# First attention's output: scaled and split in PSUM and transposed by DMA, its projection at the end of its step and evicted in the next, last sum in two steps

## The chip, the cores and the metric

The kernel runs on one core of one Trainium2 chip. The metric is the device time of one execution in microseconds. A core has TensorE (matmuls, writing PSUM), VectorE, ScalarE, GpSimd, and SyncE, which here only issues DMAs. Each runs its own instruction stream in program order; they meet through semaphores.

## The reference, cut to what matters

128 sequences of 128 tokens. Rows of a table are gathered, then come two residual blocks: an attention of 16 heads of 64 with a band mask (a query sees itself and the 64 keys before it), and a second attention of 16 heads of 16 followed by two normalised projections and a gelu.

```python
h = weight[x]
h = h + attn(layernorm(h))       # q, k, v: 256 -> 1024, 16 heads of 64, band of 64, then Wo: 1024 -> 256
h = h + ffn(layernorm(h))        # q, k, v: 256 -> 256, 16 heads of 16, softmax, Wo, l2 norm, Wff, l2 norm, gelu
```

## The kernel before, in words

Four sequences (`T = 4`) form a group; there are 32 groups. The loop runs over iterations `it`; in one iteration stages of up to four groups are in work, with distance `d` = -1, 0, 1, 2 from the group's own iteration. An iteration has 8 steps. In step `s` the first attention works on one window (`w` = 0 to 7: one half of the heads of one sequence). The table `AT` gives, for each kind of work, the step (counted on over the following iterations) of each of its pieces: `pv` and `o` of window w in step w + 1, `wo` of sequence t in step 6 + 2t, `x2T` in 8 + 2t, `z` in 12 + 2t, so `wo`, `x2T` and `z` are work of even steps, `qk2`, `v2` and `wf` of odd ones.

Each engine's order is written out by hand. `FIRST` and `SECOND` (lines 62 and 63) hold the order of TensorE's jobs in the first and second part of an even and an odd step. A step of TensorE is: `for_max` (scores for the maximum), the jobs of `FIRST`, `scores` and `scores2` with the subtraction of the maximum, the jobs of `SECOND`, and `less_max2`. Every product of two float32 operands is made of three float16 products of a high and a low half; so after each job ScalarE copies the result out of PSUM as the high half (`taken`), and VectorE writes the low half as the difference (`rest`). Four PSUM banks (`RG`, the ring) are given to the jobs by a planner in the order of `STEADY`; a job waits until the last user of its bank is `done`.

The parts that the change and the prediction touch:

- `pv` multiplies the exponentials of a window with `v` and leaves sums of each head's row in an extra column. VectorE takes their reciprocal (L635) and writes the scaled result as float32 into `o_f` (L637). TensorE transposes `o_f` (job `o`, L791), ScalarE and VectorE take the halves `oT_hi` and `oT_lo` (L497, L625). `wo` multiplies `oT` of both halves of the heads with the projection's weights.
- The result of `wo` is evicted in its own step: `h` = product + `res1` (L645), then the statistics of the second layernorm on VectorE, the power on GpSimd (L414), `x2` on ScalarE (L544), which TensorE transposes (`x2T`) in the even step after.
- VectorE's order in a step: maximum of the first scores (L693), the low halves of the first part, `sums` (sum of the second attention's exponentials L671; in even steps also the reciprocal and `v2n`, L676 and L681), the eviction of `wo`, the maximum of the second scores (L708), the low halves of the second part. `z` on TensorE waits for `v2n`.
- GpSimd's order in a step: mask and split of the window of the step before (L377, L382, L388, L391), which `pv` of this step needs, then gathers or small work. In step 4 it waits for `done["wo"]` of the whole group before, and gathers `res1` (L443). In step 5 it adds `h3` to `y` (L450).
- SyncE's queue: the indices, the transposing DMA of `qk2` (L319) in odd steps, in step 5 the store of the output and the copy of `h2` to `h3`.

## Time and profile before

| | |
|---|---|
| time of three runs, median (lowest to highest) | 3055.16 us (3054.36 to 3055.97) |
| the profiled execution's own time | 3054.31 us |
| its span | 3052.6 us |
| TensorE busy (matmuls) | 2912.2 us, 95% |
| VectorE busy | 2325.7 us, 76% |
| ScalarE busy | 1816.6 us, 60% |
| GpSimd busy | 1945.0 us, 64% |
| DMA queue of SyncE, share of 16 engines | 16.3% |
| mean granted clock of TensorE | 0.99 |

Busy time leaves out issuing, waiting and semaphore work. Matmuls are pipelined: the duration of one overlaps the next, so the time that a job takes is read from one job's start to the next job's start. The chain that ended last covers only the last stretch of the program and is of no use here; the steady loop is read from waits and from the timeline.

### The profile page before, as it was taken

How to read it: one execution, taken by the hardware profiler on the slowest of the kernel's cores; microseconds unless marked ns; L12 is line 12 of the kernel's file. 1: busy time of each engine (PE TensorE's matmuls, PEld its weight loads, DVE VectorE, ACT ScalarE, POOL GpSimd, SP SyncE). 2: the span in 40 equal slices, each digit the busy share in tenths (PEclk: the TensorE clock that was granted, in tenths of full speed). 3: DMA queues.
4: the chain of work that ended last, by engine and by line, in shares of the span. 5: the costliest groups of instructions: out<-in, count | busy, mean ns of one | idle time of the engine just before them, and what ended most of it. 6: DMA issues, size and time to landing. Idle time of an engine off the chain costs nothing. (4 is left out here: it accounts for less than half of the span.)

```text
span 3052.6 us, 90439 instructions
## 1 busy us (share of the span) xinstructions
PE 2912.2 (95%) x37582; PEld 1873.7 (61%) x37582; DVE 2325.7 (76%) x3949; ACT 1816.6 (60%) x3340; POOL 1945.0 (64%) x2105
## 2 busy tenths in 40 slices
PE   3999999999999999999999999999999999999985
PEld 1566666666666666666666666666666666666652
DVE  2677877778878778877778778777877777777774
ACT  2456656666656666656666655666655666655654
POOL 2666666666666666666666666666666666666661
PEclk8999999999999999999999999999999999999997
DMA  2022122222122222122221122222212222222212
GB/s 86 9 47 52 33 54 50 50 50 50 36 50 50 50 50 50 38 49 50 50 50 50 36 50 50 52 48 50 42 45 50 57 45 48 43 43 50 50 43 49
DMA packets 315992, 145.68 MB, mean 48 GB/s; under 512 B 283841, under 2 KB 302530, under 8 KB 315586
## 3 DMA queue, kind: packets, MB, share of 16 engines
q1 hardware_dynamic: 303298, 106.34, 16.3%
q0 software_dynamic: 12288, 33.57, 3.8%
q8 instruction: 299, 4.90, 0.6%
q14 instruction: 107, 0.88, 0.1%
HBM read 39.20 MB, written 16.78 MB: 18 GB/s over the span
## 5 line engine op out<-in xcount | busy, mean ns | idle before, releaser
L391 POOL TENSOR_TENSOR e_lo<-e_f,e_hi 128x1024 f16<-128x1024 f32 x256 | 545.4, 2130 | 22.0
L559 ACT ACTIVATE e_f<-scores 128x1024 f32<-128x1024 f32 x256 | 262.9, 1027 | 283.8 <-PE scores L843 269.9
L490 ACT ACTIVATE q_hi<-ring,bias_qk 128x512 f16<-128x512 f32 x256 | 176.1, 688 | 387.8 <-PE ring L727 387.8
L727 PE MATMUL ring<-xT_hi,w_hi 128*128 128x512 f16 x1024 | 389.6, 380 | 4.1 <-DVE k_lo L615 1.6
L727 PE MATMUL ring<-xT_lo,w_hi 128*128 128x512 f16 x1024 | 389.6, 380 | 0.0
L727 PE MATMUL ring<-xT_hi,w_lo 128*128 128x512 f16 x1024 | 389.6, 380 | 0.0
L377 POOL TENSOR_SCALAR_AFFINE_SELECT e_f<-e_f 128x1024 f32<-128x1024 f32 x256 | 282.0, 1102 | 159.3 <-ACT e_f L559 158.7
L615 DVE SCALAR_TENSOR_TENSOR q_lo<-ring,bias_qk,q_hi 128x512 f16<-128x512 f32 x256 | 191.9, 750 | 160.9 <-ACT q_hi L490 158.6
L708 DVE TENSOR_REDUCE neg_max<-scores 128x8 bf16<-128x1024 f32 x256 | 312.5, 1221 | 2.6 <-PE scores L871 1.9
L671 DVE TENSOR_REDUCE sum<-f 128x8 f32<-128x1024 f32 x256 | 309.5, 1209 | 4.8 <-ACT f L524 4.8
L693 DVE TENSOR_REDUCE neg_max<-scores 128x8 bf16<-128x1024 f32 x256 | 310.8, 1214 | 0.5 <-PE scores L835 0.5
L388 POOL CAST e_hi<-e_f 128x1024 f16<-128x1024 f32 x256 | 265.5, 1037 | 50.4 <-POOL e_f L382 50.4
L727 PE MATMUL ring<-wo_hi,oT_hi 128*128 128x256 f16 x1024 | 279.1, 273 | 0.9 <-DVE oT_lo L625 0.9
L727 PE MATMUL ring<-wo_hi,oT_lo 128*128 128x256 f16 x1024 | 279.1, 273 | 0.0
L727 PE MATMUL ring<-wo_lo,oT_hi 128*128 128x256 f16 x1024 | 279.1, 273 | 0.0
L414 POOL TENSOR_TENSOR rstd<-rstd,pow_half 128x1 f32<-128x1 f32 x128 | 72.1, 563 | 321.7 <-DVE rstd L653 321.7
L524 ACT ACTIVATE f<-scores 128x1024 f32<-128x1024 f32 x256 | 263.1, 1028 | 10.7 <-issue 5.4
L490 ACT ACTIVATE k_hi<-ring,bias_qk 128x512 f16<-128x512 f32 x256 | 176.0, 687 | 141.3 <-PE ring L727 141.3
L615 DVE SCALAR_TENSOR_TENSOR k_lo<-ring,bias_qk,k_hi 128x512 f16<-128x512 f32 x256 | 192.2, 751 | 88.0 <-ACT k_hi L490 87.7
L620 DVE TENSOR_TENSOR v_lo<-ring,v_hi 128x512 f16<-128x512 f32 x256 | 177.0, 692 | 103.1 <-ACT v_hi L493 103.1
L727 PE MATMUL ring<-v_hi,e_hi 128*128 128x66 f16 x2048 | 216.2, 195 | 32.8 <-issue 32.6
L493 ACT ACTIVATE v_hi<-ring 128x512 f16<-128x512 f32 x256 | 152.9, 597 | 155.8 <-PE ring L727 155.8
(149 smaller groups left out, 8560.7 us busy)
## 6 DMA issues: line engine op xcount, KB each, us to landing
h<-h SPq DMA_DIRECT2D x32, 512.0 KB, 3.5
out_dram<-y SPq DMA_DIRECT2D x32, 512.0 KB, 2.8
rows<-in_L_tok_weight_dram,idx POOLq DMA_INDIRECT x128
res<-in_L_tok_weight_dram,idx POOLq DMA_INDIRECT x128, 2.8
qk2T<-qk SPq DMA_TRANSPOSE x128, 4.3
q_hi<-in_L_attn_Wq_dram SPq DMA_DIRECT2D x1, 1024.0 KB
q_lo<-in_L_attn_Wk_dram SPq DMA_DIRECT2D x1, 1024.0 KB
k_hi<-in_L_attn_Wv_dram SPq DMA_DIRECT2D x1, 1024.0 KB
```

The costliest lines, as they stand in the source:

```text
L377: nc.gpsimd.affine_select(out=ef, in_=ef, compare_op=ALU.is_ge, fill=0.0, base=0, pattern=[[0, 2 * C4], [1, P]], channel_multiplier=-1).th ...
L388: nc.gpsimd.tensor_copy(e_hi[:, w % 2].rearrange("p b c n -> p (b c n)"), e_f[:, w % 2].rearrange("p b c n -> p (b c n)")).then_inc(e_h, 1)
L391: nc.gpsimd.tensor_tensor(e_lo[:, w % 2].rearrange("p b c n -> p (b c n)"), e_f[:, w % 2].rearrange("p b c n -> p (b c n)"), e_hi[:, w % 2 ...
L490: nc.scalar.activation(hi[:, n], b, ACT.Identity, bias=bias_qk[:, w, n:n + 1]).then_inc(high[kind], 1)
L524: nc.scalar.activation(f[:, t % 2, c].rearrange("p (b m) n -> p b (m n)", b=2), EF[:], ACT.Exp, scale=SCALE2).then_inc(f_exp, 2)
L559: nc.scalar.activation(e_f[:, w % 2].rearrange("p b c n -> p b (c n)"), AB[:], ACT.Exp, scale=SCALE1).then_inc(e_exp, 1)
L615: nc.vector.scalar_tensor_tensor(out=lo[:, n], in0=b, scalar=bias_qk[:, w, n:n + 1], in1=hi[:, n], op0=ALU.add, op1=ALU.subtract).then_inc ...
L620: nc.vector.tensor_tensor(v_lo[:, t, hs, 0:HD], b.rearrange("p (h d) -> p h d", d=HD), v_hi[:, t, hs, 0:HD], ALU.subtract).then_inc(done[k ...
L671: nc.vector.tensor_reduce(out=sum2[:, t % 2, c * 8:(c + 1) * 8], in_=f[:, t % 2, c], op=ALU.add, axis=AX.X).then_inc(f_sum, 1)
L693: nc.vector.tensor_reduce(out=neg_max[:, w % 2], in_=AB[:].rearrange("p b (c n) -> p b c n", c=C4), op=ALU.max, axis=AX.X, negate=True).th ...
L708: nc.vector.tensor_reduce(out=neg_max2[:, v % 2], in_=EF[:].rearrange("p b (c n) -> p b c n", c=4), op=ALU.max, axis=AX.X, negate=True).th ...
L727: ins = MM(dst, x, w, start=n == 0, stop=n == 3 * len(a) - 1, skip_group_check=True)
```

## The change

TensorE no longer transposes the first attention's output. VectorE scales it in place in PSUM, ScalarE and VectorE write `o_hi` and `o_lo` (float16, not transposed), and SyncE's queue issues two transposing DMAs per window into `oT_hi` and `oT_lo`. The banks of `pv` count as done only when `o_lo` is written. VectorE's `max2` moves between the scaling and `o_lo`. `wo` becomes the last job of the second part of its step, and is evicted in the next one: `rest` behind the first maximum, the power on GpSimd, and `x2` as ScalarE's last work of that step. The last sum on GpSimd is made in two halves, in steps 5 and 6, and the output's store and the copy to `h3` move from step 5 to step 6. Job `o` has no bank any more, so the planner gives other banks to the others.

The diff, with context and three small hunks (semaphore declarations) left out:

```diff
@@ -59,8 +59,8 @@
...
     PER = {kind: len(x) for kind, x in AT.items()}
-    FIRST = [["x2T", "k", "wo"], ["qk2", "k", "xT", "wf"]]
-    SECOND = [["z", "pv", "q", "v", "o"], ["v2", "pv", "q", "v", "o"]]
+    FIRST = [["x2T", "k"], ["qk2", "k", "xT", "wf"]]
+    SECOND = [["z", "pv", "o", "q", "v", "wo"], ["v2", "pv", "o", "q", "v"]]
...
@@ -77,7 +77,11 @@
...
-    STEADY = [job for s in range(STEPS) for part in range(2) for job in jobs(s, SPAN, part)]
+    def banked(s, live, part):
...
+        return [job for job in jobs(s, live, part) if job[0] != "o"]
...
+    STEADY = [job for s in range(STEPS) for part in range(2) for job in banked(s, SPAN, part)]
...
@@ -94,7 +98,7 @@
...
         runs = [(now - i, k, dd, m) for i in (1, 0) for s in range(STEPS) for part in range(2)
-                for k, dd, m in jobs(s, live_in(now - i), part)]
+                for k, dd, m in banked(s, live_in(now - i), part)]
...
@@ -158,7 +162,8 @@
...
         rsum = sb("rsum", [P, 2, 4], F32)
-        o_f = sb("o_f", [P, 2, 4, HD], F32)
+        o_hi = sb("o_hi", [P, 2, 4, HD], F16)
+        o_lo = sb("o_lo", [P, 2, 4, HD], F16)
...
@@ -277,6 +284,12 @@
...
+        def values(w):
...
+            b = BANK["pv", 2 * w]
+            pv = RG[:, b:b + 2, 0:4 * VW].rearrange("p b (g d) -> p b g d", d=VW)
+            return pv[:, :, :, 0:HD], pv[:, :, :, HD]
...
@@ -318,15 +331,27 @@
...
                                                qk2[:, 0:2 * H * HALF]).then_inc(qk2_in[t % 2], 16)
-                    if s == 5 and 2 in live:
-                        ge(sp, out_sum, count(it, 1, 2, 1))
+                    for d, w in before(s, live, "sm"):
...
+                        e, t = w // T, w % T
+                        cs = slice(e * C4, (e + 1) * C4)
+                        sp.wait_ge(done["pv"], count(it, 2 * W, d, 2 * w + 2))
+                        sp.sem_inc(sp_past, 1)
+                        ge(sp, made["wo"], count(it, T, d, t + 1 - T))
+                        sp.sem_inc(sp_past, 1)
+                        sp.dma_start_transpose(oT_hi[:, t, cs], o_hi[:].rearrange("p a g d -> p (a g d)")
+                                               ).then_inc(oT_in[t], 16)
+                        sp.dma_start_transpose(oT_lo[:, t, cs], o_lo[:].rearrange("p a g d -> p (a g d)")
+                                               ).then_inc(oT_in[t], 16)
+                    if s == 6 and 2 in live:
+                        ge(sp, out_sum, count(it, 2, 2, 2))
...
                         sp.dma_start(out_q[:, bass.ds(it * T - 2 * T, T), :], y[:]).then_inc(stored, 16)
-                    if s == 5 and 1 in live:
+                    if s == 6 and 1 in live:
...
                         sp.sem_inc(sp_past, 1)
-                        ge(sp, out_sum, count(it, 1, 1, 0))
+                        ge(sp, out_sum, count(it, 2, 1, 0))
...
@@ -409,7 +434,7 @@
...
                         sh.then_inc(ln1_sh, 1)
-                    for d, t in at("wo", s, live):
+                    for d, t in before(s, live, "wo"):
...
@@ -443,11 +468,12 @@
...
                                 in_offset=bass.IndirectOffsetOnAxis(ap=idx2[:, t:t + 1], axis=0)).then_inc(gathered2, 16)
-                    if s == 5 and 2 in live:
+                    if s in (5, 6) and 2 in live:
+                        some = slice(2 * (s - 5), 2 * (s - 4))
...
                         pool.sem_inc(pool_past, 1)
-                        nc.gpsimd.tensor_tensor(y[:], y[:], h3[:], ALU.add).then_inc(out_sum, 1)
+                        nc.gpsimd.tensor_tensor(y[:, some], y[:, some], h3[:, some], ALU.add).then_inc(out_sum, 1)
...
@@ -473,6 +499,13 @@
...
             def taken(it, kind, d, n):
+                if kind == "o":
+                    e, t = n // T, n % T
+                    act.wait_ge(o_f, count(it, W, d, n + 1))
...
+                    ge(act, oT_in[(t - 1) % T], 64 * (it - d) + 32 * (e + (t > 0)))
+                    nc.scalar.activation(o_hi[:], values(n)[0], ACT.Copy).then_inc(high[kind], 1)
+                    return
...
@@ -492,10 +525,6 @@
...
                                          ACT.Copy).then_inc(high[kind], 1)
-                elif kind == "o":
-                    e, t = n // T, n % T
-                    nc.scalar.activation(oT_hi[:, t, e * C4:(e + 1) * C4].rearrange("p c n -> p (c n)"), b,
-                                         ACT.Copy).then_inc(high[kind], 1)
...
@@ -536,13 +565,7 @@
...
                     for kind, d, n in jobs(s, live, 0):
-                        if kind != "wo":
-                            taken(it, kind, d, n)
-                    for d, t in before(s, live, "wo"):
-                        act.wait_ge(ln2_sh, count(it, T, d, t + 1))
-                        ge(act, made["x2T"], count(it, T, d, t - 1))
-                        nc.scalar.activation(x2[:, t % 2], h2[:, t], ACT.Identity, scale=rstd[:, 1, t:t + 1],
-                                             bias=shift[:, 1, t:t + 1]).then_inc(x2_ok, 1)
+                        taken(it, kind, d, n)
...
@@ -559,8 +582,13 @@
...
                     for kind, d, n in jobs(s, live, 1):
-                        if kind != "pv":
+                        if kind not in ("pv", "wo"):
                             taken(it, kind, d, n)
+                    for d, t in before(s, live, "wo"):
+                        act.wait_ge(ln2_sh, count(it, T, d, t + 1))
+                        ge(act, made["x2T"], count(it, T, d, t - 1))
+                        nc.scalar.activation(x2[:, t % 2], h2[:, t], ACT.Identity, scale=rstd[:, 1, t:t + 1],
+                                             bias=shift[:, 1, t:t + 1]).then_inc(x2_ok, 1)
...
@@ -589,13 +617,9 @@
...
-            def pair(w):
...
-                return RG[:, BANK["pv", 2 * w]:BANK["pv", 2 * w] + 2]
...
-                b = RG[:, BANK[kind, n]]
+                b = RG[:, BANK[kind, n]] if kind != "o" else None
...
@@ -620,22 +644,18 @@
...
                 elif kind == "o":
-                    e, t = n // T, n % T
-                    cs = slice(e * C4, (e + 1) * C4)
-                    nc.vector.tensor_tensor(oT_lo[:, t, cs].rearrange("p c n -> p (c n)"), b,
-                                            oT_hi[:, t, cs].rearrange("p c n -> p (c n)"),
-                                            ALU.subtract).then_inc(done[kind], 1)
+                    nc.vector.tensor_tensor(o_lo[:], values(n)[0], o_hi[:], ALU.subtract).then_inc(done["pv"], 2)
...
                         return
-                    pv = pair(n // 2)[:, :, 0:4 * VW].rearrange("p b (g d) -> p b g d", d=VW)
-                    nc.vector.reciprocal(rsum[:], pv[:, :, :, HD]).then_inc(o_r, 1)
+                    pv, total = values(n // 2)
+                    nc.vector.reciprocal(rsum[:], total).then_inc(o_r, 1)
                     dve.wait_ge(o_r, count(it, W, d, n // 2 + 1))
-                    nc.vector.tensor_tensor(o_f[:], pv[:, :, :, 0:HD], rsum[:].unsqueeze(3).broadcast_to([P, 2, 4, HD]),
-                                            ALU.mult).then_inc(done[kind], 2)
+                    nc.vector.tensor_tensor(pv, pv, rsum[:].unsqueeze(3).broadcast_to([P, 2, 4, HD]),
+                                            ALU.mult).then_inc(o_f, 1)
...
@@ -652,6 +672,12 @@
...
+            def max2(it, d, v):
+                dve.wait_ge(s2_ps, count(it, W, d, v + 1))
+                ge(dve, s2_less, count(it, W, d, v - 1))
+                nc.vector.tensor_reduce(out=neg_max2[:, v % 2], in_=EF[:].rearrange("p b (c n) -> p b c n", c=4),
+                                        op=ALU.max, axis=AX.X, negate=True).then_inc(m2_ok, 1)
...
@@ -692,23 +718,24 @@
...
                                                 op=ALU.max, axis=AX.X, negate=True).then_inc(m_neg, 1)
+                    for d, n in before(s, live, "wo"):
+                        rest(it, "wo", d, n)
                     for kind, d, n in jobs(s, live, 0):
                         if kind in ("x2T", "qk2", "k", "xT"):
                             rest(it, kind, d, n)
                     for d, v in before(s, live, "s2"):
                         sums(it, d, v)
-                    for kind, d, n in jobs(s, live, 0):
-                        if kind == "wo":
-                            rest(it, kind, d, n)
...
                         first_norm(it)
-                    for d, v in at("s2", s, live):
-                        dve.wait_ge(s2_ps, count(it, W, d, v + 1))
-                        ge(dve, s2_less, count(it, W, d, v - 1))
-                        nc.vector.tensor_reduce(out=neg_max2[:, v % 2], in_=EF[:].rearrange("p b (c n) -> p b c n", c=4),
-                                                op=ALU.max, axis=AX.X, negate=True).then_inc(m2_ok, 1)
+                    if not at("o", s, live):
+                        for d, v in at("s2", s, live):
+                            max2(it, d, v)
                     for kind, d, n in jobs(s, live, 1):
-                        if kind != "v2":
+                        if kind == "o":
...
+                            for dd, v in at("s2", s, live):
+                                max2(it, dd, v)
+                        if kind not in ("v2", "wo"):
                             rest(it, kind, d, n)
...
@@ -784,13 +811,8 @@
...
                         ins = product(b[:, j * VW:(j + 1) * VW], [(e_hi[ex], e_lo[ex])], [(v_hi[:, t, h], v_lo[:, t, h])])
-                elif kind == "o":
-                    pe.wait_ge(done["pv"], count(it, 2 * W, d, 2 * n + 2))
-                    of = o_f[:].rearrange("p a g d -> p (a g d)")
-                    for c in range(C4):
-                        ins = TR(b[:, c * P:(c + 1) * P], of[:, c * P:(c + 1) * P], ident[:])
                 elif kind == "wo":
-                    pe.wait_ge(done["o"], count(it, W, d, T + n + 1))
+                    pe.wait_ge(oT_in[n], 64 * (it - d + 1))
...
@@ -885,7 +907,7 @@
...
                         for_max(it, d, w)
-                    for kind, d, n in jobs(s, live, 0):
+                    for kind, d, n in banked(s, live, 0):
...
@@ -904,7 +926,7 @@
...
                         ins.then_inc(st_ps, 1)
-                    for kind, d, n in jobs(s, live, 1):
+                    for kind, d, n in banked(s, live, 1):
...
```

## Rows read from the trace of the kernel before

**Rows 1.** Waits of TensorE, 170 to 2925 us: total us, times, longest us.
```profile
PE ring L727 <- issue: 29.5, 30, 2.6
PE ring L791 <- DVE o_f L637: 6.4, 29, 0.6
```

**Rows 2.** Windows, one iteration: us; busy us (count) by engine; PEclk, DMA share, GB/s.
```profile
560.00:651.30 91.30, 90.24 (x1179) 58.31 (x1178) 72.21 (x123) 56.60 (x106) 60.61 (x66) 1.00 0.22 48
```

**Rows 3.** Timeline of TensorE, an odd step and the next one's start: start, us.
```profile
1500.27 0.39 PE L830 MATMUL scores<-ident_h,band 64*128 64x256 bf16 x4
...
1506.75 0.19 PE L727 MATMUL ring<-v_hi,e_hi 128*128 128x66 f16 x1
...
1507.48 0.38 PE L727 MATMUL ring<-xT_hi,w_hi 128*128 128x512 f16 x1
...
1510.07 0.60 PE L791 MATMUL ring<-ident,o_f 128*128 128x128 f32 x4
1510.51 0.60 PE L879 MATMUL scores<-neg_max,ident_b 128*128 128x512 bf16 x2
1511.04 0.39 PE L830 MATMUL scores<-ident_h,band 64*128 64x256 bf16 x4
...
1511.59 0.44 PE L799 MATMUL ring<-ident,x 128*128 128x128 f32 x2
```

**Rows 4.** The same in the even step behind it: `wo`, rest of the scores, `z`.
```profile
1513.15 0.27 PE L727 MATMUL ring<-wo_hi,oT_hi 128*128 128x256 f16 x1
...
1515.87 0.29 PE L843 MATMUL scores<-ident_b,neg_max 64*128 64x64 bf16 x8
...
1517.14 1.08 PE L812 MATMUL ring<-f,v2n 128*32 128x128 f32 x32
```

**Rows 5.** Timeline of VectorE and ScalarE in the same two steps.
```profile
1507.75 0.21 DVE L635 RECIPROCAL rsum<-ring 128x8 f32<-128x8 f32 x1 [0.41 <-PE ring L727]
1508.07 0.69 DVE L637 TENSOR_TENSOR o_f<-ring,rsum 128x512 f32<-128x512 f32 x1
...
1510.27 0.60 ACT L493 ACTIVATE v_hi<-ring 128x512 f16<-128x512 f32 x1 [0.61 <-PE ring L727]
1510.77 0.59 ACT L497 ACTIVATE oT_hi<-ring 128x512 f16<-128x512 f32 x1
...
1512.11 1.21 DVE L693 TENSOR_REDUCE neg_max<-scores 128x8 bf16<-128x1024 f32 x1
...
1516.27 0.49 DVE L681 TENSOR_TENSOR v2n<-v,rsum 128x128 f32<-128x128 f32 x2
```

**Rows 6.** Timeline of GpSimd and TensorE, steps 4 and 5: gathers, mask, `pv`.
```profile
1565.21 1.12 POOL L443 DMA_INDIRECT res<-in_L_tok_weight_dram,idx  x1 [0.49 <-issue]
...
1570.11 1.11 POOL L377 TENSOR_SCALAR_AFFINE_SELECT e_f<-e_f 128x1024 f32<-128x1024 f32 x1
...
1575.89 0.19 PE L727 MATMUL ring<-v_hi,e_hi 128*128 128x66 f16 x1 [1.14 <-issue]
```

**Rows 7.** Groups by line: count, busy us, mean ns, idle before.
```profile
L544 ACT ACTIVATE x<-h,shift,rstd 128x256 f32<-128x256 f32 x128 | 77.6, 606 | 0.0
L645 DVE SCALAR_TENSOR_TENSOR h<-ring,res 128x256 f32<-128x256 f32 x128 | 53.5, 418 | 3.6 <-PE ring L727 3.4
L554 ACT ACT_TABLE_LOAD x32 | 41.1, 1283 | 0.6
```

**Rows 8.** Timeline of TensorE behind two longer pauses.
```profile
1300.80 0.19 PE L727 MATMUL ring<-v_hi,e_hi 128*128 128x66 f16 x1 [2.61 <-issue]
...
2932.92 0.43 PE L791 MATMUL ring<-ident,o_f 128*128 128x128 f32 x1 [1.92 <-DVE o_f L637]
```

**Rows 9.** Windows of 1 us just behind these pauses (columns as in rows 2).
```profile
1302.00:1303.00 1.00, 1.00 (x4) 0.38 (x3) 0.85 (x2) 0.00 (x0) 1.00 (x2) 0.50 0.00 0
...
2933.00:2934.00 1.00, 1.00 (x5) 0.88 (x6) 0.00 (x0) 0.00 (x0) 0.95 (x1) 0.50 0.41 123
```

**Rows 10.** DMA issues of the page: count, us from issue to landing.
```profile
qk2T<-qk SPq DMA_TRANSPOSE x128, 4.3
```

More of the change, by code:

```diff
@@ L245, in tower_kernel @@
         o_r = sem("o_r")
+        o_f = sem("o_f")
+        oT_in = [sem(f"oT_in{t}") for t in range(T)]
         qk2_in = [sem(f"qk2_in{b}") for b in range(2)]
@@ L254, in tower_kernel @@
         v2n_ok = sem("v2n_ok")
-        made = {kind: sem(f"made_{kind}") for kind in AT if kind not in ("sm", "s2", "res1")}
+        made = {kind: sem(f"made_{kind}") for kind in AT if kind not in ("sm", "s2", "res1", "o")}
         high = {kind: sem(f"high_{kind}") for kind in ("x2T", "qk2", "k", "q", "v", "o", "z", "xT")}
```

## The prediction

> **What bounds the kernel now.** I read three views in this order. First the waits of TensorE between 170 and 2925 us, which is the steady part: in 2755 us it waited 29.5 us in 30 pauses for the first matmul of `pv`, and 6.4 us for `o_f` [rows 1]. Then the busy time over one iteration of the loop: TensorE 90.24 of 91.30 us, VectorE 72.21 us, GpSimd 60.61 us, at the full clock [rows 2]. So TensorE's own work sets the time, and every other engine is hidden behind it by the order in which TensorE's jobs are queued. The third view is the timeline of an odd and an even step (8 steps to an iteration), from which I take how much cover each hidden chain has. That cover is what this change moves about, so the prediction is a walk through two steps in the new order, each job at its duration of before.
>
> In the odd step (7 in the trace shown) TensorE starts `for_max` at 1500.27, `pv` at 1506.75, `q` at 1507.48, the transposes of `o` at 1510.07, `less_max2` at 1510.51, and the next step at 1511.04 [rows 3]. In the even step `x2T` starts at 1511.59, `wo` (behind `k`) at 1513.15, the rest of the scores at 1515.87 and `z` at 1517.14 [rows 3, 4].
>
> **Part 1: the transposes of `o` leave TensorE.** They take 1510.07 to 1510.51, 0.44 us in each of 256 windows: 113 us less. With them go the waits for `o_f`, 6 us [rows 1]. VectorE and ScalarE keep their counts: scaling, high half and low half, as before, only the halves are written before the turn. The scaling now writes PSUM. No row shows VectorE writing PSUM; its reads of PSUM into SBUF take 0.69 us at this size [rows 5]. I take 0.69, with bounds of 0.1 us less and 0.35 us more.
>
> **Part 2: the turn by DMA.** Each window issues two transposes of 128 KB on SyncE's queue, besides one of 512 KB for `qk2` in every second step, which lands in 4.3 us [rows 10]. So I bound a new one by nothing and 4.3 us, and take 2. They have long cover: the next `o_hi` on ScalarE, which waits for them, is a step (10 us or more) later, and `wo` is a step and more behind its last window. On SyncE's queue they stand ahead of the `out` store and of the copy to `h3`; the latter moves from step 5 to step 6 and behind the wait for step 6's low half. `wo`'s eviction in step 7 waits for `h3`. I get it some 0 to 3 us late for VectorE; most of that has cover, 0.5 us an iteration is left, 32 x 0.5 = 16 us.
>
> The Trainium skill (VectorE: DVE Perf Modes, The three transpose paths) gives 1309 ns for a 128x128 tile by DMA against 390 ns on TensorE, and advises TensorE where PSUM is acceptable. An estimate from that page is 8 x 1.3 = 10.5 us a window, which is about the step that covers it; the sum would then stay as it is. The row of `qk2T` puts 16 such tiles into 4.3 us.
>
> **Part 3: `wo` moves behind `q` and `v` in the even step.** This is the dear part. `z` needs `v2n`, and VectorE gets to `v2n` only by way of `k_lo`, which waits for `k`. From the end of `k` (1513.15) to the end of `v2n` (1516.27 + 0.49 = 1516.76) it takes 3.61 us, and 0.1 us for the signal [rows 4, 5]. Today TensorE fills that with `wo` (2.72 us) and the rest of the scores, 1515.87 to 1517.14, 1.27 us: a slack of 0.3 us. Without `wo` there are only the 1.27 us. TensorE pauses 3.71 - 1.27 = 2.44 us in each of 128 even steps: 312 us. The wo matmuls themselves cost the same at their new place and fill no pause there.
>
> **Part 4: the ring's banks are held longer.** `wo` takes the first bank of its own step's `pv`, so TensorE waits for `o_lo`. From the end of `pv`: the reciprocal starts at 0.27, the scaling at 0.59 [rows 3, 5], it takes 0.69, then `max2` 1.21 (now queued between scaling and `o_lo` so that `o_hi` has time), `o_lo` 0.69, less 0.1 for each of two overlaps as the pair of ScalarE evictions shows (0.50 apart at 0.60 each), and 0.1 for the signal: 3.1 us. TensorE has `q` and `v` between, 1507.48 to 1510.07, 2.59 us. Pause 0.5 us x 128 = 64 us. In the odd step the same chain ends with `max2` at 2.5 us, and `less_max2` comes at 2.59: covered, by 0.1 us. In step 1 the first norm delays that by some 0.5 us, 13 us in all.
>
> **Part 5: `x2` moves behind `v_hi` on ScalarE.** From `v`'s end: 0.20 to `v_hi`, 0.50 to `x2`, 0.61 for it, 0.1: 1.41 us [rows 5, 7]. TensorE comes to `x2T` 1511.59 - 1510.51 = 1.08 us after `v`. Pause 0.33 us x 128 = 42 us. Behind `max2` and `o_lo` VectorE is also late with `q_lo` and `v_lo`, which the window with the new half (steps 0 and 4) and bank 0 (step 0) wait for: 0.4 us more in 64 steps, 26 us. In step 4 ScalarE loads a table twice around gelu, 1.28 us each [rows 7], now without `wo` as cover; between 0 and 2.6 us late for `zT_hi`, by which VectorE's chain of Part 4 starts later. I take 1.2 us x 32 = 38 us.
>
> **Part 6: a wait that the change leaves where it is.** In step 4 GpSimd waits for the eviction of all four `wo` of the group before (its `ge` on `done["wo"]`), then issues the gathers for `res1`, and only then masks and splits the window of step 4, which `pv` of step 5 reads. The last of these evictions moves into step 5, behind `max`. Walk through step 5: `max` from 0.65 us at 1.21 [rows 5], `h` 0.42 [rows 7], so 2.2 us; 0.5 us to the first gather; 1565.21 to 1570.11, 4.9 us, for four gathers; 1570.11 to 1575.89, 5.8 us, to `pv` [rows 6]. `pv` starts at 13.4 us. TensorE is there at 1506.75 - 1500.27 = 6.5 us [rows 3]. The pause is 6.9 us; today's is 1.14 to 1.3 us [rows 6]. 5.7 us x 31 iterations = 177 us. The trace of before holds this mechanism in small: once the second gather was issued late, and TensorE's pause at `pv` grew to 2.61 us [rows 8]. What is queued behind the waiting GpSimd instruction is all its work for the next step; ScalarE's `x2` and TensorE's `x2T` follow later than that and have cover inside the long pause.
>
> **Part 7: the clock.** After that pause of 2.61 us the granted clock was 0.50 of full, which is 1.2 of 2.4 GHz; after one of 1.92 us near the end too [rows 8, 9]. In both, the lower level was granted for some 3.4 us, as neighbouring windows show, in which TensorE does 1.7 us of work: 1.7 us lost. After the 1.14 us pauses the clock stayed. A pause of 6.9 us should always do it: 31 x 1.7 = 53 us. The pauses of 2.44 us ahead of `z` lie in the range of the two that did it. A fall costs 1.7 us less the 0.5 us of Part 4 that it hides, 1.2 x 128 = 154 us if it comes each time. I take four in ten, 61 us.
>
> The Trainium skill (TensorE: Matmul & The Clock Gate, Part 1) lets idleness gate the clock to half and sustained work release it. By that rule the pauses of this change are paid a second time, and it is the ground for the third rival.
>
> **The sum**, against the profiled execution (3054.3 us, span 3052.6; the median of three runs is 3055.2, so nothing is to be added): -113 - 6 + 16 + 312 + 64 + 13 + 42 + 26 + 38 + 177 = +569. With the clock 53 + 61: +683. 3054 + 683 = 3737, I say **3740 us**, slower by 22%.
>
> **The rivals.**
> 1. TensorE stays the bound. 3054 - 119 = 2935 us. For it speaks 98.8% busy TensorE and that most waits on this page are cheap. It needs `v2n` within 1.27 us of `k`'s end instead of 3.6, and GpSimd's chain not held by `done["wo"]`. VectorE's instructions between are in program order, all with their own durations; I see no way. 4%, which also takes in that something unseen hides the pauses. This is the case on the other side; it decides at `z`: the sum of all pauses added would have to be under 0.46 us a step.
> 2. The clock falls only behind the long pause: 3054 + 569 + 53 = 3676 us. 15%.
> 3. It falls behind every pause ahead of `z`: 3676 + 154 = 3830 us. 14%.
> 4. GpSimd is not held in step 4: 3740 - 177 - 53 = 3510 us. Only if the counts mean something else than I read; 2%.
> 5. The transposes are slow, so that `o_hi` or `h3` wait for them. If a window's two take 1 us more than the step that covers them, that is 256 us on top, 4000 us. The 4.3 us for 512 KB speak against it. 4%.
> 6. The change doesn't do what it says, in that the scaled values in PSUM are reused without the banks being held: then Part 4's pauses are absent, 3740 - 64. That lies in my range and has no chance of its own.
>
> **How the numbers follow.** The forecast, pauses as summed with the clock falling in part of the steps, has 61%. The range from 3600 to 3870 takes in rivals 2 and 3, and the bounds of the scaling (0.35 us more would be 45 us in the even steps and 32 us in the odd ones); it leaves out rivals 1, 4 and 5, 10%, and some 8% of the forecast's own chance, for sums that are off by more. About 0.2% is what a measurement of this kernel can tell from no change. Slower by more: 95%; within it: 1%; faster: 4%.
>
> **What the profile after would show.** TensorE busy under 85% of the span; `L812` waiting for `v2n` some 2.4 us in each even step; a pause of about 7 us ahead of `pv` once per iteration with `res1`'s gathers just before; `wo` waiting for `o_lo` 0.5 us; granted clock at 0.5 behind the long pause. An iteration would take about 112 us instead of 91.3. I am wrong if `z` starts without a pause, which would mean that I misread the order on VectorE, or if GpSimd's gathers stay in step 4.

## The result and the profile after

The changed kernel takes 3788.99 us (median of 4 runs, 3787.4 to 3794.02), the kernel before 3055.51 us: a ratio of 1.240, 95% interval 1.2385 to 1.2422. The profiled execution took 3789.06 us with a span of 3787.3 us, 734.8 us more than that of before. The forecast was 3740 us.

The page, first the span and the busy time by engine, then two rows of DMA issues (count, us from issue to landing):

```profile
span 3787.3 us, 89478 instructions
...
PE 3050.4 (81%) x36558; PEld 1874.5 (49%) x36558; DVE 2362.4 (62%) x3949; ACT 1854.7 (49%) x3340; POOL 1951.5 (52%) x2137
...
oT_hi<-o_hi SPq DMA_TRANSPOSE x256, 2.4
oT_lo<-o_lo SPq DMA_TRANSPOSE x256, 2.5
```

TensorE lost its 113 us of transposes and is nevertheless busy 138 us longer (2912.2 before). Its idle time went from 140 to 737 us. Two different losses, then: pauses, and the same matmuls taking longer. The waits say who caused the pauses (total us, times, longest us, over the whole span):

```profile
PE ring L834 <- DVE v2n L707: 332.2, 128, 3.3
PE ring L754 <- issue: 219.0, 35, 8.5
PE scores L852 <- DVE q_lo L639: 33.3, 64, 0.7
PE ring L821 <- ACT x L590: 29.6, 61, 1.1
PE ring L754 <- DVE o_lo L647: 25.0, 50, 2.8
```

L834 is `z` (L812 before), L754 every matmul into the ring (L727), L852 the first scores, L821 `x2T`. The same view of the kernel before, also over its whole span, where the waits for `v2n` all lie near the end:

```profile
PE ring L727 <- issue: 32.6, 33, 2.6
PE ring L791 <- DVE o_f L637: 14.4, 34, 1.9
...
PE ring L812 <- DVE v2n L681: 8.0, 6, 3.3
```

The other loss is seen in windows: one whole iteration, then a microsecond around a `z` and one behind the long pause (columns as in [rows 2]).

```profile
1844.78:1958.71 113.93, 94.17 (x1133) 57.89 (x1132) 73.01 (x123) 56.80 (x104) 60.75 (x66) 0.91 0.26 57
...
1862.00:1863.00 1.00, 1.00 (x21) 0.62 (x14) 0.00 (x0) 0.00 (x0) 0.69 (x2) 0.50 0.09 20
...
1937.00:1940.00 3.00, 2.32 (x27) 1.75 (x28) 0.70 (x2) 0.00 (x0) 2.90 (x5) 0.50 0.00 0
```

An iteration takes 113.93 us, where it took 91.30 [rows 2]. Its matmuls took 90.24 us there; less 3.5 us for `o` that is 86.7, and now it is 94.17: 7.5 us an iteration, 231 us in 31, are matmuls at a granted clock of 0.50, the 1.2 GHz level. From 150 to 3750 us the clock falls 129 times, and half of the busy time at the lower level, the part lost, is 241 us. Of these falls 31 begin in the long pause of step 5 and reach past it into `pv` (71 us lost), and 93 begin at or behind one of the 125 pauses ahead of `z` in that stretch (158 us lost); the other 5 lie near the end. In the iteration shown all four `z` have one. The `z` just before it, at 1835.77, has none, though the pause was 2.82 us:

```profile
1836.00:1839.00 3.00, 3.00 (x63) 2.01 (x55) 1.59 (x4) 0.61 (x2) 2.72 (x3) 1.00 0.00 0
```

The timeline shows the pauses themselves, first TensorE, VectorE and GpSimd around two `z`, then GpSimd and TensorE in steps 4 and 5 (start, us, idle before in brackets):

```profile
1858.61 0.75 DVE L639 SCALAR_TENSOR_TENSOR k_lo<-ring,bias_qk,k_hi 128x512 f16<-128x512 f32 x1 [0.87 <-ACT k_hi L523]
...
1859.28 1.21 DVE L697 TENSOR_REDUCE sum<-f 128x8 f32<-128x1024 f32 x1
1860.52 0.25 DVE L702 RECIPROCAL rsum<-sum 128x16 f32<-128x16 f32 x1
1860.81 0.49 DVE L707 TENSOR_TENSOR v2n<-v,rsum 128x128 f32<-128x128 f32 x2
...
1886.88 1.09 POOL L402 TENSOR_SCALAR_AFFINE_SELECT e_f<-e_f 128x1024 f32<-128x1024 f32 x1
...
1887.03 1.28 DVE L707 TENSOR_TENSOR v2n<-v,rsum 128x128 f32<-128x128 f32 x2
...
1888.46 1.29 PE L834 MATMUL ring<-f,v2n 128*32 128x128 f32 x32 [3.11 <-DVE v2n L707]
...
1924.28 0.39 PE L852 MATMUL scores<-ident_h,band 64*128 64x256 bf16 x4
...
1927.31 1.12 POOL L468 DMA_INDIRECT res<-in_L_tok_weight_dram,idx  x1 [13.87 <-issue]
...
1932.21 1.10 POOL L402 TENSOR_SCALAR_AFFINE_SELECT e_f<-e_f 128x1024 f32<-128x1024 f32 x1
...
1935.46 2.12 POOL L416 TENSOR_TENSOR e_lo<-e_f,e_hi 128x1024 f16<-128x1024 f32 x1
...
1937.68 0.22 PE L754 MATMUL ring<-v_hi,e_hi 128*128 128x66 f16 x1 [6.76 <-issue]
```

VectorE goes from `k_lo` to `sum`, reciprocal and `v2n` in the order that the prediction walked, and TensorE stands meanwhile. GpSimd is idle for 13.87 us, from step 4 into step 5, which TensorE begins at 1924.28. It gathers at 1927.31, masks at 1932.21, and `pv` starts at 1937.68, behind the end of GpSimd's `e_lo`; TensorE has then waited 6.76 us. The second `v2n` took 1.28 us where the first took 0.49; I come back to it.

### The profile page after: what moved, and what is told of

Read it like the earlier page. It is cut to its first block and busy times, and to the rows that moved or that the text cites. A ratio compares the mean times of both kernels' runs of the same rounds, so it can differ in the third digit from the quotient of the medians.

```text
span 3787.3 us, 89478 instructions
## 1 busy us (share of the span) xinstructions
PE 3050.4 (81%) x36558; PEld 1874.5 (49%) x36558; DVE 2362.4 (62%) x3949; ACT 1854.7 (49%) x3340; POOL 1951.5 (52%) x2137
## 5 line engine op out<-in xcount | busy, mean ns | idle before, releaser
L507 ACT ACTIVATE o_hi<-ring 128x512 f16<-128x512 f32 x256 | 152.9, 597 | 647.7 <-DVE ring L657 647.7
L754 PE MATMUL ring<-v_hi,e_hi 128*128 128x66 f16 x2048 | 278.8, 216 | 224.1 <-issue 219.0
L834 PE MATMUL ring<-f,v2n 128*32 128x128 f32 x4096 | 178.6, 327 | 332.2 <-DVE v2n L707 332.2
L754 PE MATMUL ring<-xT_hi,w_hi 128*128 128x512 f16 x1024 | 431.5, 421 | 3.8 <-DVE k_lo L639 1.6
L754 PE MATMUL ring<-xT_lo,w_hi 128*128 128x512 f16 x1024 | 426.9, 417 | 0.0
L553 ACT ACTIVATE f<-scores 128x1024 f32<-128x1024 f32 x256 | 260.6, 1018 | 332.2 <-PE scores L901 257.6
L754 PE MATMUL ring<-xT_hi,w_lo 128*128 128x512 f16 x1024 | 421.4, 411 | 0.0
L468 POOL DMA_INDIRECT res<-in_L_tok_weight_dram,idx x128 | 126.9, 991 | 473.0 <-issue 472.7
L754 PEld LDWEIGHTS ring<-v_hi,e_hi 128*128 128x128 f16 x2048 | 222.7, 111 | 273.2 <-issue 263.1
L834 PEld LDWEIGHTS ring<-f,v2n 128*32 128x32 f32 x4096 | 136.1, 128 | 344.9 <-issue 344.9
L754 PE MATMUL ring<-wo_hi,oT_hi 128*128 128x256 f16 x1024 | 283.6, 277 | 25.6 <-DVE o_lo L647 25.0
L655 DVE RECIPROCAL rsum<-ring 128x8 f32<-128x8 f32 x256 | 52.7, 206 | 384.4 <-PE ring L754 383.0
L754 PE MATMUL ring<-wo_lo,oT_hi 128*128 128x256 f16 x1024 | 283.0, 276 | 0.0
L754 PE MATMUL ring<-wo_hi,oT_lo 128*128 128x256 f16 x1024 | 282.8, 276 | 0.0
```

The source lines that it names most:

```text
L468: nc.gpsimd.indirect_dma_start(out=res1[:, t, :], out_offset=None, in_=table[:, :], in_offset=bass.IndirectOffsetOnAxis(ap=idx2[:, t:t + 1 ...
L507: nc.scalar.activation(o_hi[:], values(n)[0], ACT.Copy).then_inc(high[kind], 1)
L553: nc.scalar.activation(f[:, t % 2, c].rearrange("p (b m) n -> p b (m n)", b=2), EF[:], ACT.Exp, scale=SCALE2).then_inc(f_exp, 2)
L754: ins = MM(dst, x, w, start=n == 0, stop=n == 3 * len(a) - 1, skip_group_check=True)
L834: ins = MM(b[2 * DH2 * a:2 * DH2 * (a + 1), c * P:(c + 1) * P], v2n[:, n % 2, 8 * c + 2 * a + e].rearrange("p e d -> p (e d)"), f[:, n % 2 ...
```

## The experiments

All variants but the last four start from the changed kernel and change nothing else; ratios are to the kernel before on the same chip. The theory: TensorE's order decides the time, by the pauses in which it waits for `v2n` and for GpSimd's chain, and each pause long enough is paid again in clock. The rivals: a pause that is taken away turns up as another wait; the clock costs little; the DMA transposes are the trouble.

**1. The gathers of `res1` one step later.** GpSimd then waits for nothing before it masks.

```diff
-          "res1": [5 + t for t in range(T)],
+          "res1": [6 + t for t in range(T)],
-                    if s == 4 and 0 in live:
+                    if s == 5 and 0 in live:
```

> The changed kernel, but GpSimd issues the gathers of res1 in step 5 behind its mask and split instead of in step 4 (res1's sums one step later too). Theory (GpSimd held in step 4 by the eviction of wo that moved into step 5): the pause of some 6.8 us ahead of pv in step 5 goes, and the low clock behind it: 3789 - 31 x 6.8 - 31 x 1.35 = 3536 us, 3500 to 3580. Rival (pv waits in step 5 for something else, the half sum of y or the gathers' own length): the pause stays or comes back a step later, 3740 to 3789 us.

Measured 3557.93 us, ratio 1.165 (1.161 to 1.168): 231 us less. Waits of TensorE, 150 to 3450 us:

```profile
PE ring L834 <- DVE v2n L707: 355.2, 121, 5.3
...
PE ring L754 <- issue: 4.8, 4, 2.3
```

The long pause is gone, `z`'s is not. What held `pv` was GpSimd's wait on `done["wo"]` with the four gathers behind it; the edit moves both behind the mask, so it also takes away the short pause of before. By difference the pair costs 231 us, where I had 177 + 53. That they agree so well is luck. Between the two traces TensorE's wait for `pv` fell by 203 us (208.1 to 4.8 in the steady part) and the time lost to the clock by 65 us (241 to 176), but `z`'s wait rose from 319 to 355 us. GpSimd now works on `e_lo` while VectorE makes `v2n`: 57 of these pairs took 1.77 us on average. The last section comes back to this.

**2. `z` behind `q`.** It gives `v2n` cover by `pv` and `q`.

```diff
-    SECOND = [["z", "pv", "o", "q", "v", "wo"], ["v2", "pv", "o", "q", "v"]]
+    SECOND = [["pv", "o", "q", "z", "v", "wo"], ["v2", "pv", "o", "q", "v"]]
```

> The changed kernel, but z is behind q in the second part of the even step instead of ahead of pv; wo stays last. Theory (z waits for v2n because wo no longer stands ahead of it): the pause of 2.6 us falls to about 0.35, the clock no longer falls there (1.6 us), and 0.5 us comes back as wo's wait for o_lo: 128 x 3.35 = 429 us less, 3360 us, 3310 to 3410. Rival (the clock is not the pauses' doing): only the pause goes, 128 x 1.8 = 230 us less, 3560 us. Second rival (the pause only moves to another wait of VectorE's chain): 3700 to 3789 us.

Measured 3619.85 us, ratio 1.185 (1.182 to 1.188): 169 us less, two fifths of the 429 us that the theory gave, and outside the ranges of both rivals too. Waits of TensorE, 150 to 3500 us, and one row of its timeline:

```profile
PE ring L754 <- issue: 277.3, 91, 8.5
PE ring L754 <- DVE o_lo L647: 185.3, 123, 2.5
...
PE ring L834 <- DVE v2n L707: 27.4, 62, 0.7
```

```profile
1760.70 0.39 PE L754 MATMUL ring<-w_hi,xT_hi 128*128 128x512 f16 x1 [1.40 <-DVE o_lo L647]
```

The wait for `v2n` fell from 319 to 27 us in the steady part, as meant. But `v` (the matmuls at 1760.70) now gets a bank of this step's `pv`, and that bank counts as done only with `o_lo`; and `pv`, which comes earlier, waits for `e_lo`. Over the whole span 294 us of waits for `v2n` went, and 228 us came back, 167 for `o_lo` and 61 ahead of `pv`. So for the pause the rival of the moved wait holds for the most part. The larger share of the gain is clock: 70 falls in the whole span instead of 132, and 146 us lost to them instead of 250.

**3. TensorE kept busy ahead of `z`.** 18 idle matmuls of 256 columns into an unused part of the bank, before the wait for `v2n`. The work and its order stay; only the clock can differ.

```diff
+                    for _ in range(18):
+                        MM(b[:, D:2 * D], w2_hi[:, 0, 0, 0:P], w2_hi[:, 1, 0], start=True, stop=True,
+                           skip_group_check=True)
```

> The changed kernel with 18 idle matmuls of 256 columns (18 x 0.113 = 2.03 us) ahead of z's wait for v2n, into columns of z's bank that nobody reads: the pause shrinks to about 0.5 us though z starts no earlier. Theory (TensorE works at half clock behind each pause ahead of z, which costs 1.6 us, of which 0.5 us hides wo's wait for o_lo): 128 x 1.1 = 141 us less, 3650 us, 3610 to 3690, with the granted clock at 1.00 behind z. Rival (the low clock lies in the waits and costs nothing): 3780 to 3800 us.

Measured 3692.94 us, ratio 1.209 (1.205 to 1.212): 96 us less with more work. A window just behind a `z`, and waits of TensorE, 150 to 3550 us:

```profile
1708.60:1709.60 1.00, 1.00 (x30) 0.88 (x27) 0.42 (x1) 0.38 (x1) 0.69 (x2) 1.00 0.40 102
```

```profile
PE ring L754 <- issue: 207.7, 32, 8.5
PE ring L837 <- DVE v2n L707: 57.9, 120, 1.1
PE ring L754 <- DVE o_lo L647: 54.0, 121, 1.1
```

The clock stays at 1.00 behind `z`. Over the steady part it falls 35 times instead of 129, and the busy time lost to it sinks from 241 to 80 us. Of these 161 us only 96 reach the end: the wait for `o_lo` grew from 25 to 54 us, since `q` and `v` at full speed cover less of it, and in 5 steps the idle matmuls hold `z` beyond `v2n`. Where the rest went stays open. So the clock is a loss by itself, 96 us for 94 falls, 1.0 us net for each.

**4. Both moves, 1 and 2.**

> gather_step5 and z_behind_q together in one kernel. Theory (the long pause of step 5 and the waits of the even step are separate terms): the two savings add, 3789 - 231 - 169 = 3389 us, 3350 to 3430; what is left over the kernel before is wo's wait for o_lo and pv's for e_lo. Rival (z_behind_q's new waits ahead of pv are GpSimd's lateness from the gathers too, and go with them): 3389 less up to 60 us, 3330 us. Second rival (the terms hide each other): above 3480 us.

Measured 3411.44 us, ratio 1.116 (1.114 to 1.119). Waits of TensorE, 150 to 3000 us:

```profile
PE ring L754 <- issue: 139.3, 83, 4.3
PE ring L754 <- DVE o_lo L647: 128.8, 84, 2.5
```

The gains add up within 22 us (231 + 169 = 400, against 378), so the two moves are nearly independent. With both made, a tenth is still lost: to the waits for `o_lo` and `e_lo`, and to the clock, which still falls 61 times from 150 to 3300 us (106 us lost).

**5. `wo` back in its old place**, with its eviction, its statistics on GpSimd, the whole last sum and the copy to `h3` in step 5. The DMA transposes, the scaling in PSUM, the place of `max2` and that of `x2` stay.

```diff
-    FIRST = [["x2T", "k"], ["qk2", "k", "xT", "wf"]]
-    SECOND = [["z", "pv", "o", "q", "v", "wo"], ["v2", "pv", "o", "q", "v"]]
+    FIRST = [["x2T", "k", "wo"], ["qk2", "k", "xT", "wf"]]
+    SECOND = [["z", "pv", "o", "q", "v"], ["v2", "pv", "o", "q", "v"]]
```

With `wo` alone moved back, and the half sums, the store and the copy left where the change put them, the engines wait for one another and the kernel never ends; so all of it went back together, and no run tells these parts of the move apart.

> The changed kernel with the move of wo undone: wo in the first part of its step, evicted there, the last sum, the store and h3's copy in step 5. The DMA transposes, the scaling in PSUM, max2's place and x2 at the end of ScalarE's step stay. Theory (the transposes free 0.44 us a window, the move of wo costs everything else): pauses ahead of z and pv are as before; left are x2T's wait (42 us), late q_lo and v_lo (26), wo of sequence 0 waiting for its DMA (1.3 us x 32 = 42), small ones (29): 3055 - 119 + 139 = 3075 us, 3020 to 3100. Rival (the transposes' gain comes in full): 2936 to 2960 us. Second rival (the DMA transposes or the scaling in PSUM are the cost): above 3300 us.

Measured 3057.76 us, ratio 1.0006 (0.9996 to 1.0015): no difference from before, and 731 us less than the change. Waits of TensorE, 150 to 3000 us:

```profile
PE ring L754 <- DMA oT_lo<-o_lo: 41.8, 31, 2.4
PE scores L901 <- DVE neg_max L679: 31.3, 43, 2.8
PE scores L852 <- DVE q_lo L639: 28.4, 61, 0.7
PE ring L754 <- issue: 26.5, 35, 2.4
PE ring L821 <- ACT x L590: 11.1, 38, 0.7
```

`z` no longer waits. The whole loss hangs on the move of `wo` and what moved with it; the turn by DMA is harmless. Nor is it a gain in this form: the 119 us that TensorE saves come back as 113 us of small waits, for the DMA once an iteration, for `max2`, `q_lo` and `x2` (the first three rows and the last).

**6 to 9. Keeping the saved 119 us.** From 5, `wo` moved to the head of the second part, ahead of `z` (so it still covers `v2n`, and `oT_lo` has half a step more), `x2` back ahead of `v_hi`, `max2` back ahead of the scaling. The four differ in step 5 alone. `tuned`: gathers in step 5, the sum in step 5, the output's store and the copy to `h3` ahead of the transposes.

```diff
-    SECOND = [["z", "pv", "o", "q", "v", "wo"], ["v2", "pv", "o", "q", "v"]]
+    SECOND = [["wo", "z", "pv", "o", "q", "v"], ["v2", "pv", "o", "q", "v"]]
```

> A version made from the theory: DMA transposes and scaling in PSUM as changed, but wo as the first job of the second part (behind the scores, ahead of z, so that it covers v2n's chain and its own DMA), evicted in its own step, max2 and x2 at their old places, the gathers of res1 behind the mask and split in step 5, the last sum whole in step 5 and the store and h3's copy ahead of the transposes on SyncE's queue. Theory: all pauses go, the transposes' 119 us and the 29 us ahead of pv are gained, 23 us of late low halves lost: 2930 us, 2910 to 2980. Rival (VectorE, whose chain o_hi, o_lo is longer than the old one, becomes late for max and holds TensorE): 3000 to 3060 us.

Measured 3122.78 us, ratio 1.023 (1.020 to 1.025): slower than before, and outside the ranges of theory and rival. A wait of TensorE, 150 to 3000 us, and the timeline of step 5:

```profile
PE ring L746 <- DMA oT_lo<-o_lo: 99.2, 29, 5.0
```

```profile
1885.56 2.37 POOL L475 TENSOR_TENSOR y<-y,h 128x1024 f32<-128x1024 f32 x1
...
1888.03 0.39 SPq L337 DMA_DIRECT2D out_dram<-y  x1
1888.61 0.48 SPq L344 DMA_DIRECT2D h<-h  x1
1889.27 1.81 SPq L353 DMA_TRANSPOSE oT_hi<-o_hi  x1
1891.13 1.26 SPq L355 DMA_TRANSPOSE oT_lo<-o_lo  x1
...
1893.80 0.27 PE L746 MATMUL ring<-wo_hi,oT_hi 128*128 128x256 f16 x1 [2.80 <-DMA oT_lo<-o_lo]
```

SyncE waits for GpSimd's sum (until 1887.93) before it issues the store, and the transposes stand behind that in its queue. `wo` of the next step pays for it.

`tuned_gather4` is `tuned` with the gathers in step 4:

```diff
-                    if s == 5 and 0 in live:
+                    if s == 4 and 0 in live:
```

> The tuned version with the gathers back in step 4. Theory (TensorE comes to pv of step 5 0.4 to 0.8 us earlier than before while GpSimd's chain is as before): the pause ahead of pv grows from 1.1 to about 1.8 us, 32 x 1.8 = 58 us more than the tuned version, and the clock may fall in some: 2990 us, 2960 to 3040. Rival (the chain starts earlier with all else): within 10 us of the tuned version.

Measured 3104.17 us, ratio 1.016 (1.014 to 1.018): 19 us less than `tuned`, where I had expected 58 us more. Waits of TensorE, 150 to 3000 us:

```profile
PE ring L746 <- issue: 81.9, 35, 4.1
...
PE ring L746 <- DMA oT_lo<-o_lo: 9.9, 10, 2.1
```

The two waits change places: without gathers in front, the sum is early enough for SyncE, but `pv` of step 5 waits.

`tuned3` puts the sum at the end of step 4, store and `h3` first on SyncE in step 5, and the adds on `res1` right behind mask and split, from step 6 on:

```diff
+                    if s == 4 and 2 in live:
...
+                        nc.gpsimd.tensor_tensor(y[:], y[:], h3[:], ALU.add).then_inc(out_sum, 1)
```

> The tuned version, with GpSimd's whole last sum at the end of step 4 (behind gelu), the gathers of res1 in step 5 behind mask and split, res1's sums right behind the mask and split from step 6 on, and the output's store and h3's copy first in step 5 on SyncE's queue, so that no transpose stands behind them. Theory (what was left in the tuned version was wo waiting for a transpose issued 2.3 us late, v2n held back beside GpSimd's e_lo, and the clock that fell behind these pauses): they go; TensorE's transposes' 119 us and the 29 us ahead of pv are gained, some 45 us of short waits are lost: 2955 us, 2925 to 2990. Rival (the longer chain of low halves on VectorE holds TensorE anyway): 3030 to 3080 us.

Measured 3016.78 us, ratio 0.987 (0.985 to 0.988): faster than before, but 27 us above the top of the range. Waits of TensorE, 150 to 2900 us:

```profile
PE ring L746 <- DMA oT_lo<-o_lo: 36.5, 29, 2.2
```

`tuned2` is `tuned` with step 5's transposes ahead of store and `h3`, as the changed kernel has them:

```diff
-                    if s == 5 and 2 in live:
-                        ge(sp, out_sum, count(it, 1, 2, 1))
...
-                        sp.dma_start(h3[:], h2[:]).then_inc(h3_in, 16)
...
+                        sp.dma_start(h3[:], h2[:]).then_inc(h3_in, 16)
```

> The tuned version with only one thing changed: in step 5 the two transposes of o are issued ahead of the output's store and h3's copy. Theory (99 us of waits for the transposed halves in the tuned version come from the store and the copy that stood ahead on the queue, and a fall of the clock goes with each): wo's wait falls by 2.3 us in 32 iterations and the clock stays up; z still waits for v2n beside e_lo: 3117 - 74 - 30 = 3015 us, 2985 to 3045. Rival (the transposes land late by themselves): 3090 to 3120 us.

Measured 3001.93 us, ratio 0.983 (0.982 to 0.985), inside what was expected, and the lowest median of all (its runs, 3000.84 to 3009.01 us, and those of `tuned3`, 3006.35 to 3019.99 us, overlap). Waits of TensorE, 150 to 2900 us:

```profile
PE scores L857 <- DVE neg_max L718: 20.7, 32, 1.0
PE ring L826 <- DVE v2n L706: 16.3, 20, 1.5
...
PE ring L746 <- DMA oT_lo<-o_lo: 7.4, 10, 2.9
```

So the kernel with the DMA transposes can be 54 us faster than the one before, where `wo` keeps its cover of `v2n` and nothing long stands ahead of the transposes on SyncE. Not all of the 54 us need be theirs: this version also masks ahead of the gathers, and the kernel before waited 29.5 us for `pv` behind them [rows 1]. No run gives that move to the kernel before alone.

## Why the prediction was right, and where it was off

The two long waits and the path to each came out as forecast, and the time is 49 us above it, inside the range. That closeness is partly luck: the pauses were summed too high and the clock's term came out at half of what it cost. Rival 3, at 3830 us, was 41 us off on the other side, so the time alone doesn't choose between the two; the counts of Part 7 below do. By the same parts, over the whole spans:

| term | forecast | measured | from |
|---|---|---|---|
| Part 1, `o` and its waits | -119 | -127 | 113 of transposes, 14.4 of waits, both gone |
| Part 3, `z` waits for `v2n` | 312 | 324 | 332.2 - 8.0 |
| Part 4, `wo` waits for `o_lo` | 77 | 25 | waits |
| Part 5, `x2T` | 42 | 30 | waits |
| Part 5, `q_lo`, `v_lo` | 26 | 33 | waits |
| Parts 2 and 5, `h3` late, gelu in step 4 | 54 | none seen | |
| Part 6, `pv` behind the gathers | 177 | 186 | 219.0 - 32.6 |
| Part 7, clock | 114 | 231 | 7.5 x 31 |
| sum | 683 | 702 | of 734.8 |

Of the 33 us left over, 20 are matmul time outside the 31 iterations (138 + 113 - 231).

- **Part 1** held. The scaling in PSUM takes 0.70 us in the timeline, as its reads did.
- **Part 2** held in what matters: 2.4 and 2.5 us to landing, against the 2 us that I took. That excludes rival 5, the slow transposes. The page of the Trainium skill that I weighed there (VectorE: DVE Perf Modes, The three transpose paths) gives 1309 ns a tile; one such DMA turns four tiles, so this case has 0.6 us a tile from issue to landing, and the measurement decides. `h3` came late as feared: VectorE's `h` waits for it 2.15 us on average in 31 iterations (66.8 us), but TensorE waits for `h` by name only 0.8 us in all.
- **Part 3** held, and experiments 2 and 5 show it: with cover for `v2n` its wait falls to 27 us, with `wo` back in place it goes. Without disturbance the pause is 2.3 us, a little under the 2.44 forecast; what made the total larger is `v2n` itself, below.
- **Part 4** was over-sized: 77 forecast, 25 measured. I walked from the end of `pv` to `wo` at full clock, but `pv`, `q` and `v` run right behind `z`'s pause, at 0.50, and so cover more. The trace shows it: behind the 92 `z` with a fall (150 to 3650 us) the wait for `o_lo` is 0.07 us on average, behind the 29 without one 0.43 us, near the 0.5 forecast. In experiment 3, with the clock kept, the wait is 54 us over the steady part. I had seen the offset, and used it only to shorten the clock's term.
- **Part 5** held for `x2T` and `q_lo` in direction, with 61 and 64 occasions; the wait for `x2T` comes in half of the even steps. The gelu term left no wait of its own: `zT_lo` holds TensorE 1.0 us in all.
- **Part 6** held step by step: `pv` starts 13.4 us into step 5, as walked, the pause is 6.76 us against 6.9, the gathers stand just before it, and experiment 1 takes it away whole.
- **Part 7** is the step that failed, in three of its figures. The first is "I take four in ten" for the falls behind `z`: it was 93 of 125, three in four. By the length of the pause, those of 2.3 us brought a fall in 36 of 59 cases, those of 2.8 us in 26 of 32, those of 3.1 us in 29 of 29. The second is the size: 1.7 us from [rows 8, 9] held behind `z` (158 us in 93 falls, 90 of them with 3.4 us at the lower level), but behind the long pause it was 2.3 us (71 us in 31 falls, each of 6.8 us or more, some of that inside the pause). The third is the 0.5 us that I took off for `o_lo`; the busy time shows no such reduction, the saving appears in Part 4. My two rows, at 1.92 and 2.61 us, both had a fall, and the pause that I had forecast lay between them; four in ten had no row on its side. Rival 3, a fall behind every one, overstates it: 32 of the 125 had none, and its 3830 us stood on the over-sized pauses too. The Trainium skill (TensorE: Matmul & The Clock Gate, Part 1) speaks of idleness that brings the clock down; the trace agrees with that direction, at 0.50 behind most of these pauses and at 1.00 behind none of the 31 long ones.

Of the other rivals: 1 (TensorE stays the bound) and 2 (clock only behind the long pause) are excluded by the waits and the windows, 4 (GpSimd not held) by experiment 1, which would then have changed nothing. 6 is excluded by the `o_lo` waits of experiments 2 and 3.

Four forecasts on the variants missed: experiment 2, `tuned`, `tuned_gather4`, which stood on the time expected of `tuned`, and `tuned3`, in which `wo` still waited 36.5 us for the transposed halves. The first two failed for one reason, a queue that I didn't walk. In experiment 2 it was the ring's banks (the next job to want one was `v`, not `wo`), in `tuned` SyncE's queue, where a store that waits for GpSimd held back transposes that needed nothing from it.

## What to carry to other kernels

- Before a job is moved on the engine that sets the time, list what it covered for the others at its old place. The 2.72 us of `wo` ahead of `z` were the cover of `v2n`, and without them TensorE waited 332 us there, against 119 us saved by the change.
- Count a pause of TensorE with its clock: here a fall behind `z` cost 1.7 us of busy time, 1.0 us net in experiment 3, and one followed most pauses of 2.3 us and more.
- A wait placed early in an in-order queue (`done["wo"]` on GpSimd, the store on SyncE) holds everything behind it. After a move, look for each wait whose producer went later, and move that wait too; for experiment 1 that was two lines and 231 us.

## What the runs showed of the hardware

The product `v2n` (VectorE, both inputs float32 in SBUF) takes longer while GpSimd masks. In the changed kernel, between 150 and 3650 us, 59 pairs of it that lay beside GpSimd's two mask instructions took 1.12 us on average, and 59 pairs beside nothing or beside a gather took 0.49 us. Before, all 120 pairs lay beside nothing or a gather, at 0.49 us. The groups by line, over the whole span (busy us, mean ns), before and after:

```profile
L681 DVE TENSOR_TENSOR v2n<-v,rsum 128x128 f32<-128x128 f32 x256 | 64.2, 292 | 4.6 <-DVE rsum L676 0.2
```

```profile
L707 DVE TENSOR_TENSOR v2n<-v,rsum 128x128 f32<-128x128 f32 x256 | 102.8, 441 | 4.6 <-DVE rsum L702 0.2
```

These 38.6 us are why `z`'s pauses differ: the pair took 0.49 us ahead of every pause of 2.3 us, 0.99 ahead of those of 2.8 and 1.27 on average ahead of those of 3.1. Beside `e_lo` the pair took still longer: 1.77 us on average in 57 pairs of `gather_step5`, and 1.56 in 31 pairs of `tuned2`, the longest 2.43. The sum just before it, with one input, keeps its 1.21 us. The Trainium skill (SBUF — State Buffer, Who interferes with whom) says that a VectorE instruction with two inputs in SBUF contends with GpSimd instructions that read SBUF, and that one with at most one SBUF input, outside the two-port modes, doesn't. The trace agrees with both halves. Experiment 1 moved the overlap and `v2n` slowed with it, but no run changes the overlap alone, so the cause rests on the counts and on that page.

Pauses of the same length, at the same place in the loop, did and didn't bring the granted clock to 0.50: of the 2.3 us ones 36 of 59 did. The 1.14 us pause of [rows 6] didn't; one of 1.1 us near the end of the changed kernel, at 3630.15, did. I had expected one answer for one length.
